# A gated MLP with adapters: x's second quarter loaded beside its weights, the first load split, and the short chunk's low parts made once and multiplied last

### What does this kernel compute?

```python
def lora_add(base, inp, A, B):            # A, B: the adapter that the sequence picked, rank 16
    t = einsum('bri,bni->bnr', A, inp)
    return base + einsum('bor,bnr->bno', B, t) * 0.5

gate = lora_add(x @ W_gate.T, x, A_gate, B_gate)      # W_gate, W_up: 1376 x 512
up   = lora_add(x @ W_up.T,   x, A_up,   B_up)
act  = silu(gate) * up
x = x + lora_add(act @ W_down.T, act, A_down, B_down) # W_down: 512 x 1376
low = einsum('bsi,bir->bsr', x, lora_A[label])        # rank 32
x = x + x @ W.T + einsum('bsr,or->bso', low, lora_B_w) * 0.5
```

### Which lines change?

The first array of the input now holds, side by side, the first quarter of chunk 0's weights, the first quarter of x, the second quarter of the weights and the second quarter of x. It is loaded by three transfers: 384 KB (weights and the first 512 tokens), 256 KB (the other 512 tokens), 640 KB (second quarter of weights and x). The remaining half of the weights (256 KB) and the last two quarters of x follow. VectorE makes hi and lo of the second quarter of weights, too.

For the short chunk, VectorE subtracts the 96 shared columns once instead of four times, and ScalarE copies the result to the other three places. TensorE multiplies all hi parts of a half first, for all quarters, and then the lo parts. VectorE makes the mixes T1 and T3 between the two halves of the short chunk rather than after them.

```diff
-PIECES = 2
+PIECES = 3
+FIRST_LOADS = 3
...
-            sp.dma_start(full_and_w[:, 0:QUAD + TOK], first).then_inc(first_loaded, 16)
-            sp.dma_start(w_raw[:, 0, w0_pieces[1]], w_gate_up[0, :, w0_pieces[1]]).then_inc(w0_loaded, 16)
-            for k in range(1, HC):
+            bounds = (0, QUAD + HALF, QUAD + TOK, 2 * (QUAD + TOK))
+            for i in range(FIRST_LOADS):
+                cols = slice(bounds[i], bounds[i + 1])
+                sp.dma_start(full_and_w[:, cols], first[:, cols]).then_inc(first_loaded[i], 16)
+            sp.dma_start(w_raw[:, 0, w0_pieces[2]], w_gate_up[0, :, w0_pieces[2]]).then_inc(w0_loaded, 16)
+            for k in range(2, HC):
                 load_x(k)
...
             for k in range(HC):
-                if k == 1:
+                if k == 2:
                     act.wait_ge(w0_loaded, 16)
-                    cols = w0_pieces[1]
-                    nc.scalar.copy(plain(w_hi, 0)[:, cols], w_raw[:, 0, cols]).then_inc(w_hi_ready, 1)
-                act.wait_ge(first_loaded if k == 0 else x_loaded[k], 16)
-                for tok in x_pieces[k]:
-                    nc.scalar.copy(x_hi[:, k, tok], x_full[:, k, tok]).then_inc(x_hi_ready, 1)
+                    nc.scalar.copy(plain(w_hi, 0)[:, w0_pieces[2]], w0_raw[2]).then_inc(w_hi_ready, 1)
+                    act.wait_ge(x_loaded[0], 16)
+                if k == 3:
+                    act.wait_ge(x_loaded[1], 16)
+                for n, tok in enumerate(x_pieces[k]):
+                    if k < 2:
+                        act.wait_ge(first_loaded[2 * k + n], 16)
+                    nc.scalar.copy(x_hi[:, k, tok], x_full[k][:, tok]).then_inc(x_hi_ready, 1)
...
+            for g in range(2):
+                act.wait_ge(short_lo_ready, 3 * g + 1)
+                once = short_lo[:, :, g, 0:1, 0:SHORT].bitcast(F32).broadcast_to((P, HC, PAIRS_OF_SEQS - 1, SHORT))
+                nc.scalar.copy(short_lo[:, :, g, 1:PAIRS_OF_SEQS, 0:SHORT], once).then_inc(short_lo_copied, 1)
             act.wait_ge(first_products_done, 1)
...
             for k in range(HC):
-                if k == 1:
-                    cols = w0_pieces[1]
+                if k < 2:
+                    cols = w0_pieces[k]
+                    dve.wait_ge(first_loaded[2 * k], 16)
+                    nc.vector.tensor_copy(plain(w_hi, 0)[:, cols], w0_raw[k]).then_inc(w0_hi_ready, 1)
+                    dve.wait_ge(w0_hi_ready, k + 1)
+                    lo(plain(w_lo, 0)[:, cols], w0_raw[k], plain(w_hi, 0)[:, cols], w_lo_ready)
+                if k == 2:
+                    cols = w0_pieces[2]
                     dve.wait_ge(w_hi_ready, 1)
-                    lo(plain(w_lo, 0)[:, cols], w_raw[:, 0, cols], plain(w_hi, 0)[:, cols], w_lo_ready)
+                    lo(plain(w_lo, 0)[:, cols], w0_raw[2], plain(w_hi, 0)[:, cols], w_lo_ready)
...
             for g in range(2):
+                if g == 1:
+
+                    dve.wait_ge(x_lo_ready, HC + 1)
+                    mix(T1, mix_full(T3), mix_full(T1))
+                    mix(T3, mix_full(T2), mix_full(T3))
                 for i, ((out, raw), (hi, _)) in enumerate(zip(short_parts(short_lo, g), short_parts(short_hi, g))):
                     dve.wait_ge(short_hi_ready, 3 * g + i + 1)
+                    if i == 0:
+                        out, raw, hi = out[:, :, 0, :], raw[:, :, 0, :], hi[:, :, 0, :]
                     lo(out, raw, hi, short_lo_ready)
...
-
-            dve.wait_ge(x_lo_ready, HC + 1)
-            mix(T1, mix_full(T3), mix_full(T1))
-            mix(T3, mix_full(T2), mix_full(T3))
...
-                pe.wait_ge(w_hi_ready, 1)
+                if k == 1:
+                    pe.wait_ge(w0_hi_ready, 2)
+                else:
+                    pe.wait_ge(w_hi_ready, 1)
...
             for g in range(2):
+                pe.wait_ge(short_hi_ready, 3 * (g + 1))
                 for k in range(HC):
-                    if k == 0:
-                        pe.wait_ge(short_hi_ready, 3 * (g + 1))
-                        pe.wait_ge(short_lo_ready, 3 * (g + 1))
-                    if g == 1 and k == HC - 1:
-
+                    short_chunk(k, g, short_hi, (x_hi, x_lo))
+                pe.wait_ge(short_lo_ready, 3 * (g + 1))
+                pe.wait_ge(short_lo_copied, g + 1)
+                for k in range(HC):
+                    if g == 1 and k == 1:
                         pe.wait_ge(t_again_ready, 1)
                         pe.wait_ge(t_lo_ready, 1)
                         for f in range(2):
                             gate_up_adapters(f, f, 0, first_banks(f)[0], short=f == 1)
-                    mm = short_chunk(k, g)
+                    mm = short_chunk(k, g, short_lo, (x_hi,))
                 mm.then_inc(t_done, 1)
```

More of the change, by code:

```diff
@@ L64, in gated_lora_mlp_then_lora_linear, with full_row @@
         early_act = sb("early_act", [P, 10, TOK], F32R)
[L65 to L72, removed]
+        full_and_w = sb("full", [P, 2 * QUAD + 6 * TOK], F32)
+        first_w_raw = [full_and_w[:, k * (QUAD + TOK):k * (QUAD + TOK) + QUAD] for k in range(2)]
+        def full_row(i):
+            at = min(i + 1, 2) * QUAD + i * TOK
+            return full_and_w[:, at:at + TOK]
+        x_full = [full_row(k) for k in range(HC)]
+        first_act = full_row(4)
+        silu = full_row(5)
+        silu_short = silu[0:SHORT]
+        kept = [silu[:, n * HALF:(n + 1) * HALF] for n in range(2)]
         w_raw = sb("w_raw", [P, 2, 2 * H], F32)
@@ L112, in act_row @@
         def act_row(f):
-            return full[:, (f - FIRST_W) % 5, :]
+            return full_row((f - FIRST_W) % 5)
         def act_half(f, n):
@@ L125, in mix_full @@
         def mix_full(t):
-            tok = slice(0, HALF) if t in (T1, T4) else slice(HALF, TOK)
-            return x_full[:, 0:2, tok] if t in (T1, T3) else x_full[:, 2:4, tok]
+            h, tok = 0 if t in (T1, T3) else 1, slice(0, HALF) if t in (T1, T4) else slice(HALF, TOK)
+            rows = full_and_w[:, h * 2 * (QUAD + TOK):] if h else full_and_w[:, 0:2 * (QUAD + TOK)]
+            rows = rows[:, 0:2 * TOK].rearrange("p (k c) -> p k c", k=2) if h else rows.rearrange("p (k c) -> p k c", k=2)[:, :, QUAD:]
+            return rows[:, :, tok]
         mix_hi = [parts[:, 2 * t, :] for t in range(4)]
@@ L142, in one_block @@
             return part[:, one_at[b]:one_at[b] + H]
-        one_raw = [w_raw[:, 0, 0:H], w_raw[:, 0, H:2 * H], full[:, 4, 0:H], full[:, 4, H:2 * H]]
+        one_raw = [w_raw[:, 0, 0:H], w_raw[:, 0, H:2 * H], first_act[:, 0:H], first_act[:, H:2 * H]]
         def one_loaded_block(half, rows):
-            raw = (w_raw[:, 0, :], full[:, 4, :])[half]
+            raw = (w_raw[:, 0, :], first_act)[half]
             return raw.rearrange("p (k c) -> p k c", c=H)[:, :, rows * PAIR:(rows + 1) * PAIR]
@@ L163, in gated_lora_mlp_then_lora_linear @@
         mix1_hi, mix1_lo = [{t: act[order[i]] for t, i in mix_step.items()} for act in (act_hi, act_lo)]
-        mix1 = {T1: halves(w_raw[:, 1, :]), T2: halves(full[:, 5, :]), T3: halves(sums[:, :]), T4: halves(w_raw[:, 1, :])}
+        mix1 = {T1: halves(w_raw[:, 1, :]), T2: halves(silu), T3: halves(sums[:, :]), T4: halves(w_raw[:, 1, :])}
         a_down_hl = a_late[:, :].rearrange("p (f c) -> p f c", f=FC)
@@ L174, in gated_lora_mlp_then_lora_linear @@
         down_short_lo = t_both[:, :, :].rearrange("p a (b c) -> p (a b) c", c=H)
-        t_down = [sums[SHORT:P, :], full[SHORT:P, 5, :]]
+        t_down = [sums[SHORT:P, :], silu[SHORT:P]]
         a_one_raw = b_raw[:, 0, 0:A1]
@@ L181, in gated_lora_mlp_then_lora_linear @@
         t_one = b_raw[0:GROUP, 0, :]
-        first_loaded = sem("first_loaded")
-        x_loaded = [sem(f"x_loaded{i}") for i in range(HC)]
+        first_loaded = [sem(f"first_loaded{i}") for i in range(FIRST_LOADS)]
+        x_loaded = [sem(f"x_loaded{i}") for i in range(2, HC)]
         w0_loaded = sem("w0_loaded")
@@ L258, in gated_lora_mlp_then_lora_linear @@
         short_lo_ready = sem("short_lo_ready")
+        short_lo_copied = sem("short_lo_copied")
         first_products_done = sem("first_products_done")
@@ L294, in gated_lora_mlp_then_lora_linear @@
         engines = ctx.enter_context(nc.Block())
-        w0_pieces = [slice(0, 2 * P), slice(2 * P, 2 * H)]
+        w0_pieces = [slice(0, QUAD), slice(QUAD, 2 * QUAD), slice(2 * QUAD, 2 * H)]
+        w0_raw = [first_w_raw[0], first_w_raw[1], w_raw[:, 0, w0_pieces[2]]]
         x_pieces = [[slice(0, HALF), slice(HALF, TOK)]] + [[slice(0, TOK)]] * (HC - 1)
@@ L378, in load_x @@
             def load_x(k):
-                sp.dma_start(x_full[:, k, :], x_t[k * P:(k + 1) * P, :]).then_inc(x_loaded[k], 16)
-            sp.dma_start(full_and_w[:, 0:QUAD + TOK], first).then_inc(first_loaded, 16)
-            sp.dma_start(w_raw[:, 0, w0_pieces[1]], w_gate_up[0, :, w0_pieces[1]]).then_inc(w0_loaded, 16)
-            for k in range(1, HC):
```

(31 more changed lines are left out.)

### Where does the old version spend its time?

One profiled execution on the slowest core, in us unless ns is written; L12 is line 12 of the kernel. 1 busy time (PEld: TensorE's weight loads), 2 busy tenths in 40 slices (PEclk: granted clock), 3 DMA queues, 4 the chain that ended last, 5 costly groups with the idle time before them and its releaser, 6 DMA issues.

```text
span 226.6 us, 3272 instructions
## 1 busy us (share of the span) xinstructions
PE 221.0 (98%) x1087; PEld 184.5 (81%) x1087; DVE 177.6 (78%) x262; ACT 114.5 (51%) x176; POOL 2.6 (1%) x6
## 2 busy tenths in 40 slices
PE   6799999999999999999999999999999999999995
PEld 2589988877888888887878888888888898889884
DVE  3689899999897989898987693315287999887873
ACT  4686596675564847566565563205232645362300
POOL 1000000000000000000000000000000300000000
PEclk9999999999999999999999999999999999999999
DMA  6993141125423232231303403496520000000045
GB/s 214 382 271 113 45 153 38 33 64 155 134 62 113 69 94 77 93 92 61 94 3 85 137 0 107 114 364 251 138 85 0 1 0 3 0 1 0 0 172 201
DMA packets 15585, 22.78 MB, mean 101 GB/s; under 512 B 2514, under 2 KB 10098, under 8 KB 15570
## 3 DMA queue, kind: packets, MB, share of 16 engines
q1 hardware_dynamic: 15568, 22.59, 31.8%
q10 hardware_dynamic: 2, 0.00, 0.0%
HBM read 20.48 MB, written 2.10 MB: 100 GB/s over the span
## 4 chain that ended last, share of the span: by engine, by line
PE 95%; DMA 3%; ACT 0%; SPq 0%; DVE 0%; issue 0%
PE psum L1186 34%; PE psum L1135 29%; PE psum L1405 8%; PE psum L1175 5%; PE psum L1360 4%; PE psum L1284 4%; PE psum L1199 4%; DMA full<-x_t 3%; PE psum L1381 3%; PE psum L1145 2%; PE psum L1154 1%; PE psum L1416 1%; ACT parts L588 0%; DVE full L1126 0%; SPq L383 0%; SPq L382 0%
## 5 line engine op out<-in xcount | busy, mean ns | idle before, releaser
L1186 PE MATMUL psum<-parts,w_hi 128*128 128x512 f32 x224 | 70.0, 394 | 0.0
L1186 PEld LDWEIGHTS psum<-parts,w_hi 128*128 128x128 f32 x224 | 40.0, 189 | 7.3 <-issue 0.5
L1186 PE MATMUL psum<-parts,w_lo 128*128 128x512 f32 x112 | 43.6, 390 | 0.0
L756 DVE TENSOR_TENSOR w_lo<-w_raw,w_hi 128x512 fp32r<-128x512 f32 (+5 forms) x42 | 21.3, 527 | 17.9 <-ACT w_hi L659 17.4
L1135 PE MATMUL psum<-parts,w_hi 128*128 128x512 f32 x128 | 34.3, 389 | 0.0
L1135 PEld LDWEIGHTS psum<-parts,w_hi 128*128 128x128 f32 x128 | 23.9, 188 | 4.9
L1186 PEld LDWEIGHTS psum<-parts,w_lo 128*128 128x128 f32 x112 | 21.0, 188 | 4.6
L756 DVE TENSOR_TENSOR parts<-full,parts 128x1024 fp32r<-128x1024 f32 (+1 forms) x21 | 20.9, 1017 | 4.7 <-ACT parts L543 2.8
L825 DVE TENSOR_TENSOR full<-psum,full 128x512 f32<-128x512 f32 x24 | 16.5, 686 | 5.7 <-ACT full L560 3.3
L1135 PE MATMUL psum<-parts,w_lo 128*128 128x512 f32 x64 | 19.7, 389 | 0.0
L1135 PE MATMUL psum<-early_act,w_hi 128*128 128x512 f32 x64 | 17.2, 391 | 0.0
(11 more groups left out here) (127 smaller groups left out, 353.5 us busy)
## 6 DMA issues: line engine op xcount, KB each, us to landing
w_raw<-w_gate_up SPq DMA_DIRECT2D x10, 512.0 KB, 3.5
full<-x_t SPq DMA_DIRECT2D x7, 512.0 KB, 6.6
b_raw<-b_gate_up SPq DMA_DIRECT2D x72, 48.0 KB, 2.0
w_raw<-w_down SPq DMA_DIRECT2D x11, 256.0 KB, 2.8
out_t<-full SPq DMA_DIRECT2D x7, 256.0 KB, 2.2
b_raw<-b_gate_up SPq DMA_DIRECT2D x8, 96.0 KB, 3.4
full<-first SPq DMA_DIRECT2D x1, 640.0 KB, 3.5
sums<-a_gate_up SPq DMA_DIRECT2D x8, 64.0 KB, 5.5
```

The lines of the kernel that those rows point to most:

```text
L756: nc.vector.tensor_tensor(out, raw, hi.bitcast(F32), ALU.subtract).then_inc(ready, 1)
L1186: mm = nc.tensor.matmul(out, w, v[k], start=first and k == 0 and w is w_h and v is v_hi, stop=closes and k == 1 and w is w_l, skip_group_c ...
```

### How long did it take before?

| | |
|---|---|
| median time, 3 runs | 228.25 us |
| profiled execution: its own time | 228.35 us |
| its span in the trace | 226.6 us |
| TensorE matmuls busy | 221.0 us (98%) |
| VectorE busy | 177.6 us (78%) |
| ScalarE busy | 114.5 us (51%) |
| granted TensorE clock, mean | 0.999 of full speed |
| share of TensorE in the chain that ended last | 95% |
| share of the loads of x in that chain | 3% |

### What did the forecast say?

The prediction took TensorE's unbroken stretch, begun by the landing of x's second quarter, to bound the kernel. Starting it 1.1 us earlier gave 228.25 less 1.1, about 227.2 us, between 226.6 and 227.9.

### What happened to the run time?

About level: a run takes 0.25% less time than it did.

The changed kernel takes 227.63 us (median of 14 runs, 227.24 to 228.22) against 228.26 us for the kernel before in the same number of runs: a ratio of 0.9975, with a 95% interval from 0.9966 to 0.9984. That is 0.63 us. The profiled execution of the changed kernel is one of its quicker ones, 227.38 us with a span of 225.6 us; the one of the kernel before took 228.35 us. The two traces therefore stand 0.97 us apart, more than the medians do.

The account below looks back on a forecast made before the run.

Parts of the forecast that it names:

- TensorE is what sets the end from the second quarter on: Once x's second quarter is rounded, TensorE never waits again, from 9.25 us to the stores; an earlier start counts.
- the second quarter would land at about 6.9 us: x's second quarter, behind 1280 KB instead of 1536 KB, lands between 5.59 and 8.06 us, put at about 6.9 us.
- by when it has finished the first: TensorE was to be done with x's first quarter when the second could begin, at about 8.15 us.
- the term "1.1 us": TensorE's matmuls on x's second quarter begin at about 8.15 us, 1.1 us earlier than 9.25 us.
- The wait that the forecast was built on: TensorE's start on x's second quarter waits for that quarter's landing, followed by its rounding of 1.04 us on ScalarE.
- the third quarter opens no new gap: x's third quarter is rounded at 10.4 us, while the second quarter's matmuls keep TensorE busy to 10.95 us.
- almost no slack: VectorE is free for the adapter's scaling near 22.6 us, TensorE frees it near 22.4 us; adapters start about 1 us earlier.
- two copies of 1.1 us each on ScalarE: ScalarE's two copies for the short chunk take about 1.1 us each, ahead of the next chunk's weights.
- twice their length as the way to a slower kernel: Copies twice 1.1 us delay the adapter input's low parts some 1.2 us: about 229.4 us; slower by over 0.2%: chance 0.05.

### Why was the prediction right, and where its size was off?

The prediction was faster, 227.2 us between 226.6 and 227.9. Measured were 227.63 us: the direction and the range held, the gain was 0.63 us where 1.1 us was forecast.

The main cause. The kernel is faster because TensorE begins its unbroken stretch, the matmuls on x's second quarter, about 0.7 us earlier. They start at 8.45 us on average in the six traces with the new loads and every matmul of the first quarter (8.28, 8.42, 8.41, 8.76, 8.66, 8.19), and at 9.11 us in the three traces with the old loads (9.25, 9.06, 9.02), which is 0.66 us. The 84 matmuls of the short chunk, which follow without a gap, start at 16.78 us on average in the same six and at 17.54 us in the same three, which is 0.76 us. These are single executions of kernels that are alike up to there, and the measured 0.63 us agrees with either figure within their spread.

The earlier start reaches the end only because the short chunk's part lets VectorE be ready earlier for the adapter's scaling, the operation that must come before the adapters can be multiplied. With the new loads alone the kernel took 228.22 us, nothing gained; with the short chunk's part alone 228.14 us, nothing gained; with the new loads alone and 1.06 us (1.22 less 0.16) of VectorE's work left out it took 227.68 us, the gain of the whole change.

Point by point:

- That TensorE is what sets the end from the second quarter on, so that a start earlier by some amount is worth that amount: it held, as long as the adapters do not have to wait. Run time less the start of chunk 2's adapters (at 40.8 to 41.9 us) lies between 186.4 and 186.8 us in all ten traces.
- That the second quarter would land at about 6.9 us, be rounded by 8.0 us and start TensorE at 8.15 us, "by when it has finished the first": this is the step that failed. In the changed kernel's trace it had landed by 6.20 us and was rounded by 7.25 us, but TensorE had not finished the first quarter. Its 12 matmuls took 3.52 us where 12 of the following ones take 2.72 us (8.16 us for 36), because the first ones ran at about half the pace, up to about 6.4 us. So the start came at 8.45 us on average and not at 8.15 us (0.30 us), against an average of 9.11 us and not the 9.25 us of the one trace of before (0.14 us); the term "1.1 us" measured 0.66 us. The landing was put 0.7 us too late, which cost nothing, since TensorE was busy until after 8.15 us; the end of the first quarter was put too early, and that decided. The wait that the forecast was built on, for the landing, no longer ended last, and the measured time came to lie in the stated range only because that reached up to 227.9 us.
- That TensorE's own work on the first quarter did not count before and counts now: with four matmuls of it left out, the kernel before stayed at 228.18 us and its second quarter started at 9.02 us, while the changed kernel's started at 7.88 us. The prediction had not priced it. That run still took 227.77 us, because TensorE then waited 0.48 us at the adapters, for a chain that began with the landing of the adapters' A and ran through VectorE and ScalarE's second copy.
- That the third quarter opens no new gap: it held. It was rounded by 9.76 us (8.71 and 1.05) in the changed kernel's trace, before TensorE had finished the second, and no trace shows a gap there.
- That VectorE would be free for the scaling near 22.6 us with almost no slack: it was free at 21.87 us in the changed kernel's trace, with 0.64 us to spare, but this was an execution with an early landing of the adapters' A (rounded at 13.27 us, against 13.96 to 14.36 us in the six other traces with the new loads). With four matmuls fewer and A rounded 1.1 us later, nothing was left. "Almost no slack" is thus the better account. With the new loads alone VectorE had none, and the time fell by nothing.
- That two copies of 1.1 us each on ScalarE would do no harm, with twice their length as the way to a slower kernel: they took 1.15 us each. But they are not free. VectorE waits 1.49 us until ScalarE has made the second one and rounded the next weights, so that of the 2.4 us less of subtracting only about 0.7 us reached the scaling (with the short chunk's part alone VectorE was free at 22.35 us, before at 23.03 us).

The Trainium skill, in "TensorE: Matmul & The Clock Gate", Part 1, says that the number of slow matmuls at the start varies from run to run of one kernel. Each kernel here has one trace, so these show it only between kernels that begin alike: with the same 8 warm-up matmuls, the first quarter's 12 ran at full pace from 5.56 us at the latest in the kernel before, and only from about 6.4 us in the changed kernel.

Three things stay open. Of the changed kernel's runs, from 227.24 to 228.22 us, only the one at 227.38 us has a trace, so how much of this spread is VectorE's and how much the slow first matmuls' is not known. The 8 warm-up matmuls end at 4.92 us in the changed kernel, about when the first quarter could begin, and no run changes their number. And within the short chunk's part, the low parts made once and the earlier mixes were never tried apart.

### What carries over to other kernels?

Two chains that end almost together have to be shortened together. Here VectorE was ready 0.52 us before TensorE let it begin; either half of the change alone measured nothing, and keeping only "the useful part" would have lost all of it. To ask whether an engine's time is the reason, take work from it and put it nowhere: moving it later on an engine that works in order only moves the wait. The relief has to reach the wait, though: in the changed kernel VectorE spent most of it waiting for ScalarE. And when an input is brought in earlier, check what the engine that waits for it is doing at that time, at the pace it really has there.

### What did the runs show of the hardware?

TensorE starts with matmuls 0.43 us apart, about twice the 0.23 us of later ones, and the switch came at different times in different executions: in the kernel before the last warm-ups were already quick (3.30 us for eight), in the changed one all eight took 3.59 us and the first real matmuls were slow too. The granted clock of the profile does not show it: it reads 1.00 in every stretch from 1 to 9 us in both, and 0.998 to 1.0 as a mean over the whole of each run. The spacing of the matmuls does.

An early wait can hide this. With x rounded late the slow first matmuls cost nothing, since TensorE idled for 0.5 to 1.6 us afterwards in the traces with the old loads; with x rounded early they are on the path.

VectorE and ScalarE take their operations strictly in order, as the Trainium skill has it in "TensorE: Matmul & The Clock Gate", under "Architectural detail: the array is 16× 32×32, not 1× 128×128". The runs agree for VectorE: a low part of 1.23 us moved behind the adapter's scaling made chunk 2's adapters, 15 us later, start 0.43 us late.

The landing of the adapters' A, a set of eight small loads, varied by about 1.1 us among the seven traces with the new loads (first rounded at 13.27 to 14.36 us), more than the whole gain of the change; in the three with the old loads it stayed within 13.65 to 13.81 us. One more load ahead of them in the queue had them issued 0.34 us or more later (from 4.96 us on at the earliest, against 4.62 us at the latest).
